# Splitting GpSimd's operations on a butterfly factor from 1024 and 2048 columns into 512

## The chip, the cores and the metric

The kernel runs on the 8 cores of one Trainium2 chip. Each core takes 2 of the 16 sequences and the whole of the weights; nothing passes between the cores. The metric is the device time of the slowest core, in microseconds (us). Each core has a matrix engine (TensorE, PE in the profile), VectorE (DVE), ScalarE (ACT), GpSimd (POOL) and SyncE (SP, which only issues transfers here). Each engine works through its own queue in order and waits on semaphores. SBUF is the memory that all of them work from, and PSUM takes PE's products.

## What is computed

A decoder of two layers on `x` (16, 112, 256) with a context of 375 tokens per sequence: in each layer self-attention, cross-attention and a feed-forward block, each behind a layer norm. What matters here is the feed-forward block of the first layer. It multiplies by `W_exp` and by a butterfly (ten stages that pair a hidden index with the one that differs in one bit), takes a gelu, and goes through a second butterfly and `W_con`:

```
def butterfly(y, weights, dim):
    for stage in range(weights.shape[0]):
        s = 2 ** stage
        nb = dim // (2 * s)
        yr = y.reshape(*lead, nb, 2, s)
        a = yr[..., 0, :]
        b = yr[..., 1, :]
        w = weights[stage].reshape(nb, s, 2, 2)
        na = w[..., 0, 0] * a + w[..., 0, 1] * b
        nb2 = w[..., 1, 0] * a + w[..., 1, 1] * b
        y = jnp.stack([na, nb2], axis=-2).reshape(*lead, dim)
    return y
```

The first layer's cross-attention (16 heads of 16) adds two softmaxes, one over the sequence and one over the context, weighted by a gate per head.

## The kernel before

Both butterflies are linear and do not depend on `x`, so the kernel folds them into the weights. The seven low stages become eight 128x128 matrices. The three high stages (`HIGH` = 3) are applied to the weights themselves, which lie in SBUF as 128 partitions by 8 tiles (`NHT`) by 256 columns (`D`): a high stage multiplies each tile by one weight per partition and adds its partner tile times another.

For the up factor this is `fold_up`, shared by ScalarE (L942, the partner times its weight, into `f_part`) and VectorE (L1356, the tile times its weight plus `f_part`). For the down factor it is `fold_down(j)` on GpSimd, three rounds of four operations: two crossed multiplies of 1024 columns each into `d_part` (L1677), one straight multiply of 2048 columns (L1678), and after a wait for these three (semaphore `d_folded`) one add of 2048 columns (L1680), for which the next round waits. The rounds go back and forth between `d_wcon` (in the tile `pk_down`) and `d_w1` (printed as `d_w`). Behind the third round stand in GpSimd's queue a memset of part of `V` (L1701, `c_ones`) and the quantization of the second layer's weights (L1688 to L1694, `m_weights`). PE takes the folded result in L454, for which it waits until `d_folded` is full.

Beside this, the cross-attention of the first layer runs on PE, ScalarE and VectorE. On VectorE, in the order written out by hand in the body of `vector`: row maxima `negmax` (L1274) and copies of turned scores into `PT` (L1287) from PSUM, then `factors("x", 0)`: `den` times the gate (L1295), its reciprocal (L1302), and a copy that repeats each of the 32 factors 16 times into `wide` (L1304), all three in SBUF alone. Behind it stand `fold_up(1, 0)` and `fold_up(1, 1)`, four L1356 each, which write `f_g`, and then the next maxima and copies. PE turns `wide` in L423. On ScalarE the eight L942 of that round stand behind the exponentials (L916).

The order of all five queues is written out by hand, and a wait holds up all that stands behind it.

Of the kernel before, what the change touches and what calls it, by code (L numbers as in the profile page):

```python
# [17 lines left out]
ALU = mybir.AluOpType  # L18
# [13 lines left out]
NHT = HID // 128  # L32
# [35 lines left out]
def bcast(ap, dim, n):  # L68

    shape = list(ap.shape)  # L70
    shape.insert(dim, n)
    return ap.unsqueeze(dim).broadcast_to(shape)
# [47 lines left out]
def build(nc, a, out):  # L120
    with ExitStack() as ctx:
        def sb(name, shape, dt=F32):
            return ctx.enter_context(nc.sbuf_tensor(name, shape, dt))

        s = Sems(nc, ctx)
# [50 lines left out]
        part = sb("part", [128, 2 * KD * T])  # L176
# [14 lines left out]
        d_part = col["d_low"][:, 0:NHT * D].rearrange("p (t d) -> p t d", t=NHT)  # L191
# [76 lines left out]
        def blocks(ap):  # L268
            return ap.rearrange("p (n e) -> p n e", e=BLK)

        def rounded(engine, sem, done, dst, sc, xr, magic):

            steps = (
                lambda: engine.tensor_tensor(xr, xr, magic, ALU.add),  # L274
                lambda: engine.tensor_tensor(xr, xr, magic, ALU.subtract),
                lambda: engine.tensor_tensor(dst, xr, bcast(sc, 2, BLK), ALU.mult))
            for n, step in enumerate(steps):
                engine.wait_ge(s(sem), done + n)
                step().then_inc(s(sem), 1)
# [1358 lines left out]
        def gpsimd(gp):  # L1638
            def low(name, coef, work, up):


                at, old = 2 * NHT, coef[:, 0:2 * NHT].rearrange("p (t n) -> p t n", t=NHT)
                for i in range(1, LOW):
                    n = 1 << i
                    new = work[:, (i % 2) * 1024:(i % 2) * 1024 + 2 * n * NHT].rearrange("p (t n) -> p t n", t=NHT)
                    c = coef[:, at:at + 2 * n * NHT]
                    at += 2 * n * NHT
                    if i > 1:
                        gp.wait_ge(s(name), i - 1)
                    if up:  # L1650
                        gp.tensor_tensor(new.rearrange("p t (r j) -> p t r j", r=2), bcast(old, 2, 2),  # L1651
                                         c.rearrange("p (t r j) -> p t r j", t=NHT, r=2), ALU.mult).then_inc(s(name), 1)
                    else:
                        gp.tensor_tensor(new.rearrange("p t (n c) -> p t n c", c=2), bcast(old, 3, 2),
                                         c.rearrange("p (t n c) -> p t n c", t=NHT, c=2), ALU.mult).then_inc(s(name), 1)
                    old = new

            def bias(sem, n, b, ap):

                gp.wait_ge(s("n_xn%d" % b), n + 1)  # L1660
                gp.tensor_tensor(X[:, b, :], X[:, b, :], ap[0:T, :], ALU.add).then_inc(s(sem), 1)

            def fold_down(j):

                step = 1 << (HIGH - 1 - j)
                old, new = (d_wcon, d_w1) if j % 2 == 0 else (d_w1, d_wcon)

                def split(ap):
                    return ap.rearrange("p (i c n) d -> p i c n d", c=2, n=step)

                def weight(c):
                    return bcast(d_highc[:, HIGH - 1 - j, :, c], 2, D)

                if j > 0:
                    gp.wait_ge(s("d_folded"), 4 * j)
                for c in range(2):
                    gp.tensor_tensor(split(d_part)[:, :, c], split(old)[:, :, 1 - c], split(weight(1))[:, :, c], ALU.mult).then_inc(s("d_folded"), 1)  # L1677
                gp.tensor_tensor(new[:], old[:], weight(0), ALU.mult).then_inc(s("d_folded"), 1)  # L1678
                gp.wait_ge(s("d_folded"), 4 * j + 3)
                gp.tensor_tensor(new[:], new[:], d_part, ALU.add).then_inc(s("d_folded"), 1)  # L1680

            def m_weights(c):

                src, xr, magic = [w.rearrange("p (n e) -> p n e", e=BLK) for w in (m_all[:, c * FF:(c + 1) * FF], m_xr, m_magic)]
                gp.wait_ge(s("m_scales"), 4 * c + 4)
                if c > 0:
                    gp.wait_ge(s("m_wq"), c)
                gp.tensor_tensor(xr, src, bcast(m_rs[:, c % 2, :], 2, BLK), ALU.mult).then_inc(s("m_xr"), 1)  # L1688
                gp.wait_ge(s("m_powers"), 2 * c + 2)
                gp.tensor_tensor(xr, xr, magic, ALU.add).then_inc(s("m_rounded"), 1)  # L1690
                gp.wait_ge(s("m_rounded"), 2 * c + 1)
                gp.tensor_tensor(xr, xr, magic, ALU.subtract).then_inc(s("m_rounded"), 1)  # L1692
                gp.wait_ge(s("m_rounded"), 2 * c + 2)
                gp.tensor_tensor(src, xr, bcast(m_sc[:, c % 2, :], 2, BLK), ALU.mult).then_inc(s("m_wq"), 1)  # L1694

            def c_ones(b):


                gp.wait_ge(s("x_weighted"), (b + 1) * NU)
                beside = V[:, b, 1:].rearrange("p t (g x) d -> p t g (x d)", x=2)[:, :, :, HD:3 * HD]  # L1700
                gp.memset(beside, 1.0).then_inc(s("v_ones"), 1)  # L1701

            def m_hidden(b, h):
                part, scales = slice(h * FH, (h + 1) * FH), slice(h * FH // BLK, (h + 1) * FH // BLK)
                rounded(gp, f"m_hidden{b}{h}", NQX - 3, blocks(h_q[b][:, part]), t_sc[:, b, scales], blocks(h_xr[b][:, part]), blocks(h_magic[b][:, part]))

            gp.memset(V[:], 0.0).then_inc(s("v_zeros"), 1)
            gp.memset(P[:], 0.0).then_inc(s("p_zeros"), 1)
            gp.wait_ge(s("ld_attn"), 16)
            for b in range(NB):  # L1710
                bias("a_xb", 0, b, col["a_bo"])
            gp.wait_ge(s("ld_up"), 16)
            low("f_low", col["f_low"], f_lowA, True)
            gp.wait_ge(s("ld_xown"), 16)
            for b in range(NB):
                bias("x_xb", 1, b, col["x_bo"])
            gp.wait_ge(s("ld_down"), 16)
            low("d_low", col["d_low"], d_lowA, False)
            gp.wait_ge(s("ld_fbias"), 16)
            gp.tensor_tensor(col["f_bo"], col["f_bo"], col["f_bd"], ALU.add).then_inc(s("f_bias"), 1)  # L1720
            gp.wait_ge(s("d_low"), LOW - 1)
            for j in range(HIGH):
                fold_down(j)
            gp.wait_ge(s("f_bias"), 1)
            c_ones(0)
            m_weights(0)
            m_weights(1)
            m_weights(2)
            bias("f_xb", 2, 0, col["f_bo"])
            m_weights(3)  # L1730
            bias("f_xb", 2, 1, col["f_bo"])
            m_weights(4)
            c_ones(1)
            m_weights(5)
            m_hidden(0, 0)
            m_hidden(0, 1)
            m_hidden(1, 0)
# [155 lines left out]
```

## Time and profile before

| | |
|---|---|
| time, median of 3 runs | 228.21 us (228.11 to 229.07) |
| the profiled execution's own time | 227.95 us |
| span of its slowest core (core 0) | 226.2 us |
| spans of cores 0 to 7 | 226.2, 223.2, 223.4, 223.7, 223.5, 225.7, 223.6, 223.0 us |
| mean granted clock of PE, cores 0 to 7 | 0.962, 0.977, 0.977, 0.977, 0.977, 0.955, 0.969, 0.977 |
| busy, core 0: PE | 183.4 us (81%) |
| busy, core 0: VectorE | 149.3 us (66%) |
| busy, core 0: ScalarE | 112.3 us (50%) |
| busy, core 0: GpSimd | 102.1 us (45%) |
| chain that ended last, by engine | PE 46%, VectorE 21%, ScalarE 10%, DMA 10%, issue 6%, GpSimd 4% |

The span goes from a core's first instruction to its last; the time of an execution is that of the slowest core with what lies around its span, here 227.95 - 226.2 = 1.75 us. An instruction's busy time goes from its start to its end on its engine, and includes what it stands still for once it has been started. The chain is followed back from the last instruction, at each step to what released it.

### The profile page before, as it was taken

Reading aid. Unit: us, or ns where it says so; the run is one execution under the profiler, and the core shown is the slowest. Engines: PE = TensorE matmul, PEld = TensorE weight load, DVE = VectorE, ACT = ScalarE, POOL = GpSimd, SP = SyncE. Lnnn points to the kernel's source line nnn. Section 1 sums busy time; section 2 is a strip of 40 time slices with the busy share of each in tenths; the row PEclk is TensorE's granted clock in tenths of the full one; section 3 lists DMA queues with packets and bytes.
Section 4 is the critical chain, followed back from the end, with each engine's and each line's share of the span. In section 5 each row is a group of like instructions: output and inputs, shape, how many; then the busy total and the mean of one; then the engine's idle time right before and its main releaser. Section 6 shows DMA issues by size and latency. Waiting matters only on the chain.

```text
span 226.2 us, 3833 instructions; the slowest of 8 cores (223.0 to 226.2 us)
## 1 busy us (share of the span) xinstructions
PE 183.4 (81%) x1382; PEld 120.4 (53%) x1382; DVE 149.3 (66%) x317; ACT 112.3 (50%) x361; POOL 102.1 (45%) x72
## 2 busy tenths in 40 slices
PE   0798968799996049868999987798999999897693
PEld 0664743455654034637978654466664565454352
DVE  2223553887879999999766774567555234789970
ACT  3333218566658075353933755635736577542301
POOL 9300199999999602196763910003800610004720
PEclk9999999999999857999999999889999999999889
DMA  6999999000000000000000000000000000000000
GB/s 129 309 338 331 332 353 331 39 0 3 0 3 0 0 1 0 3 0 1 3 1 3 0 0 0 3 0 1 3 0 0 4 0 3 0 3 0 0 13 27
DMA packets 2258, 12.66 MB, mean 56 GB/s; under 512 B 256, under 2 KB 960, under 8 KB 1600
## 3 DMA queue, kind: packets, MB, share of 16 engines
q1 hardware_dynamic: 2096, 12.21, 16.7%
q8 instruction: 11, 0.18, 0.3%
q10 hardware_dynamic: 144, 0.21, 0.3%
q14 instruction: 7, 0.06, 0.1%
HBM read 12.19 MB, written 0.23 MB: 55 GB/s over the span
## 4 chain that ended last, share of the span: by engine, by line
PE 46%; DVE 21%; ACT 10%; DMA 10%; issue 6%; POOL 4%; SPq 2%; ACTq 0%; DVEq 0%; POOLq 0%
DMA pk_up<-up 10%; PE PS L569 5%; PE PS L394 4%; PE PS L657 3%; PE PS L475 3%; PE PS L465 3%; ACT P L916 3%; DVE negmax L1274 3%; PE PS L536 3%; PE PS L585 3%; PE PS L410 2%; POOL f_lowA L1651 2%; PE PS L384 2%; DVE PT L1287 2%; PE PS L431 2%
## 5 line engine op out<-in xcount | busy, mean ns | idle before, releaser
L916 ACT ACTIVATE P<-PS,negmax 112x112 f32<-112x112 f32 x64 | 28.7, 461 | 15.0 <-DVE negmax L1274 9.9
L1690 POOL TENSOR_TENSOR pk_xown<-pk_xown 128x704 f32<-128x704 f32 x6 | 10.1, 1676 | 50.6 <-DVE pk_xown L1452 50.6
L394 PE MATMUL PS<-pk_base,P 112*125 112x112 f32 x128 | 18.5, 285 | 4.8 <-issue 1.6
L394 PEld LDWEIGHTS PS<-pk_base,P 112*125 112x125 f32 x128 | 15.5, 188 | 11.9 <-issue 4.7
L1274 DVE TENSOR_REDUCE negmax<-PS 112x2 f32<-112x224 f32 (+1 forms) x32 | 19.7, 656 | 1.9 <-PE PS L384 1.9
L1287 DVE COPY PT<-PS 125x448 f32<-125x448 f32 x32 | 18.5, 614 | 2.2 <-PE PS L394 2.2
L384 PE MATMUL PS<-K,Q 64*112 64x487 f32 x64 | 18.1, 642 | 0.7 <-ACT P L916 0.6
L1688 POOL TENSOR_TENSOR pk_xown<-pk_fp,m_sc 128x704 f32<-128x704 f32 x6 | 8.4, 1399 | 14.6 <-DVE m_sc L1445 14.3
L274 POOL TENSOR_TENSOR K<-K,V 112x352 f32<-112x352 f32 x3 | 2.7, 889 | 25.8 <-DVE V L1424 25.8
L1015 ACT ACTIVATE PT<-PS 125x896 f32<-125x896 f32 x12 | 10.8, 914 | 4.9 <-PE PS L569 4.9
L916 ACT ACTIVATION_READ_ACCUMULATOR P<-PS,negmax 112x1 f32 x64 | 13.1, 204 | 0.0
L569 PE MATMUL PS<-Q,c_K 64*125 64x448 f32 x48 | 11.4, 574 | 0.0
L304 PE MATMUL PS<-pk_base,xn 112*128 112x112 f32 x20 | 4.1, 299 | 8.1 <-DMA pk_first<-first 6.8
L873 ACT ACTIVATE xnT<-PS 128x224 f32<-128x224 f32 x12 | 4.3, 357 | 12.5 <-PE PS L304 9.8
L1692 POOL TENSOR_TENSOR pk_xown<-pk_xown 128x704 f32<-128x704 f32 x6 | 10.1, 1685 | 0.5
L635 PE MATMUL PS<-pk_up,xnT 128*112 128x352 f32 x32 | 9.8, 459 | 0.0
L423 PE MATMUL PS<-pk_base,wide 112*128 112x112 f32 x12 | 2.4, 318 | 8.8 <-DVE PT L1287 8.8
L867 ACT ACTIVATE logvar<-meanvar,eps 112x1 f32<-112x1 f32 x12 | 3.5, 292 | 12.0 <-DVE meanvar L1198 12.0
L1680 POOL TENSOR_TENSOR d_w<-d_w,pk_down 128x2048 f32<-128x2048 f32 x2 | 9.0, 4514 | 0.2
L657 PE MATMUL PS<-pk_down,d_lowA 128*112 128x256 f32 (+1 forms) x24 | 7.8, 476 | 1.3 <-ACT d_lowA L1045 0.8
L1390 DVE TENSOR_REDUCE negmax<-PS 112x4 f32<-112x448 f32 x8 | 4.9, 622 | 6.1 <-PE PS L509 6.1
L977 ACT ACTIVATE pk_up<-PS,negmax 112x112 f32<-112x112 f32 x24 | 8.2, 365 | 1.5 <-DVE negmax L1390 1.5
(210 smaller groups left out, 475.4 us busy)
## 6 DMA issues: line engine op xcount, KB each, us to landing
pk_fp<-fp SPq DMA_DIRECT2D x1, 2112.0 KB, 34.4
pk_up<-up SPq DMA_DIRECT2D x1, 2084.0 KB, 21.9
pk_down<-down SPq DMA_DIRECT2D x1, 2072.0 KB, 27.5
pk_xown<-xown SPq DMA_DIRECT2D x1, 1282.0 KB, 13.1
pk_rope<-rope SPq DMA_DIRECT2D x1, 1024.0 KB, 29.0
pk_cross<-cross SPq DMA_DIRECT2D x1, 768.0 KB, 14.7
pk_ctx<-ctx SPq DMA_DIRECT2D x1, 750.0 KB, 8.0
pk_xaux<-xaux SPq DMA_DIRECT2D x1, 649.0 KB, 9.8
```

Of the source, the lines that this page charges most:

```text
L384: last = pe.matmul(PS[0:T, bank + i, 0:T + TC], Q[strip(i), b, u // 2, masked(u % 2, j), :], K[strip(i), b, u // 2, :], start=True, stop=True)
L394: last = pe.transpose(PS[0:KT, bank, t * T:(t + 1) * T], P[:, g % 2 + 2 * i, t * KT:(t + 1) * KT], ident[0:T, 0:T])
L569: last = pe.matmul(PS[0:KT, bank + i, 0:R * T], c_K[strip(i), b, m, t * KT:(t + 1) * KT], Q[strip(i), b, m].rearrange("p c t -> p (c t)"), ...
L635: last = pe.matmul(PS[0:T, bank + gu, 0:FH], xnT[:, k, tokens(b)], m_wgu[:, k, gu * FF + h * FH:gu * FF + (h + 1) * FH], start=k == 0, sto ...
L657: last = pe.matmul(PS[0:T, SUMS[b], 0:D], hqT[b][0:n, t, :], m_wdT[0:n, t, :], start=t == 0, stop=t == NTD - 1)
L916: last = act.activation(P[:, r, at:at + n], PS[0:T, bk.at(name) + i, lo:lo + n], ACT.Exp, bias=negmax[:, b, u, r, w:w + 1], accum_out=den[ ...
L1015: act.activation(PT[0:KT, at:at + 2, :], PS[0:KT, bk.at(name):bk.at(name) + 2, 0:R * T], ACT.Exp).then_inc(*bk.read(name))
L1274: last = v.tensor_reduce(negmax[:, b, u, g % 2::2, w], PS[0:T, bank:bank + 2, lo:hi], AX.X, ALU.max, negate=True)
L1287: v.tensor_copy(tiles, PS[0:KT, bk.at(name), 0:(NK + 1) * T].rearrange("p (t q) -> p t q", q=T)).then_inc(*bk.read(name))
L1680: gp.tensor_tensor(new[:], new[:], d_part, ALU.add).then_inc(s("d_folded"), 1)
L1690: gp.tensor_tensor(xr, xr, magic, ALU.add).then_inc(s("m_rounded"), 1)
L1692: gp.tensor_tensor(xr, xr, magic, ALU.subtract).then_inc(s("m_rounded"), 1)
```

## The change

Every GpSimd operation of `fold_down` is cut into operations of 512 columns on 128 partitions. The two crossed multiplies become two each, the straight multiply and the add four each, so a round has 12 operations instead of 4, and the three rounds 36 instead of 12. The semaphore `d_folded` is raised by the last operation of each group, so the waits stay where they were: one ahead of the adds and one ahead of the next round. The arithmetic and the order of the groups are the same.

```
                 for c in range(2):
-                    gp.tensor_tensor(split(d_part)[:, :, c], split(old)[:, :, 1 - c], split(weight(1))[:, :, c], ALU.mult).then_inc(s("d_folded"), 1)
-                gp.tensor_tensor(new[:], old[:], weight(0), ALU.mult).then_inc(s("d_folded"), 1)
+                    for lot in range(2):
+                        part = (slice(None), slice(2 * lot, 2 * lot + 2)) if step == NHT // 2 else (slice(2 * lot // step, (2 * lot + 2) // step), slice(None))
+                        last = gp.tensor_tensor(split(d_part)[:, :, c][(slice(None), *part)], split(old)[:, :, 1 - c][(slice(None), *part)],
+                                                split(weight(1))[:, :, c][(slice(None), *part)], ALU.mult)
+                    last.then_inc(s("d_folded"), 1)
+                for t in range(0, NHT, 2):
+                    last = gp.tensor_tensor(new[:, t:t + 2], old[:, t:t + 2], weight(0)[:, t:t + 2], ALU.mult)
+                last.then_inc(s("d_folded"), 1)
                 gp.wait_ge(s("d_folded"), 4 * j + 3)
-                gp.tensor_tensor(new[:], new[:], d_part, ALU.add).then_inc(s("d_folded"), 1)
+                for t in range(0, NHT, 2):
+                    last = gp.tensor_tensor(new[:, t:t + 2], new[:, t:t + 2], d_part[:, t:t + 2], ALU.add)
+                last.then_inc(s("d_folded"), 1)
```

GpSimd's queue before, from the second round of the fold to the first quantization behind it (the names are the tile written and the tiles read; `x2` is two in a row):

```order
L1677 TENSOR_TENSOR pk_down<-d_w,pk_down 128x2x512 x2
L1678 TENSOR_TENSOR pk_down<-d_w,pk_down 128x2048
L1680 TENSOR_TENSOR pk_down<-pk_down 128x2048
L1677 TENSOR_TENSOR pk_down<-pk_down 128x4x256 x2
L1678 TENSOR_TENSOR d_w<-pk_down 128x2048
L1680 TENSOR_TENSOR d_w<-d_w,pk_down 128x2048
L1701 MEMSET V 125x24x32
L1688 TENSOR_TENSOR pk_xown<-pk_fp,m_sc 128x704
```

The same place with the change:

```order
L1679 TENSOR_TENSOR pk_down<-d_w,pk_down 128x512 x4
L1683 TENSOR_TENSOR pk_down<-d_w,pk_down 128x512 x4
L1687 TENSOR_TENSOR pk_down<-pk_down 128x512 x4
L1679 TENSOR_TENSOR pk_down<-pk_down 128x2x256 x4
L1683 TENSOR_TENSOR d_w<-pk_down 128x512 x4
L1687 TENSOR_TENSOR d_w<-d_w,pk_down 128x512 x4
L1709 MEMSET V 125x24x32
L1696 TENSOR_TENSOR pk_xown<-pk_fp,m_sc 128x704
```

Each row of one or two operations has become four of a quarter or half the size; nothing has changed places. The lines behind the fold are numbered 8 higher.

The other queues are the same in both kernels. VectorE's stands like this around the first `factors`, before and after alike:

```order
L1274 TENSOR_REDUCE negmax<-PS 112x2 x2
L1287 COPY PT<-PS 125x4x112 x2
L1295 TENSOR_TENSOR den<-den,x_gate 112x32
L1302 RECIPROCAL den<-den 112x32
L1304 COPY wide<-den 112x512
L1356 SCALAR_TENSOR_TENSOR f_g<-pk_up 128x257 x8
L1274 TENSOR_REDUCE negmax<-PS 112x2 x2
L1287 COPY PT<-PS 125x4x112 x2
```

## Rows read from the trace of the kernel before

**Rows 1.** Busy tenths in 40 slices of the span, PE of core 0.

```profile
PE   0798968799996049868999987798999999897693
```

**Rows 2.** Chain that ended last, core 0: start us, us, engine, what.

```profile
69.43 2.33 DVE den L1295
...
77.17 3.25 DVE f_g L1356 x8
```

**Rows 3.** Timeline, VectorE, core 0: start us, us, engine, line, operation, out<-in, count.

```profile
69.35 2.40 DVE L1295 TENSOR_TENSOR den<-den,x_gate 112x32 f32<-112x32 f32 x1
...
72.17 5.08 DVE L1304 COPY wide<-den 112x512 f32<-112x512 f32 x1
77.17 3.24 DVE L1356 SCALAR_TENSOR_TENSOR f_g<-pk_up 128x257 f32<-128x257 f32 x8
```

**Rows 4.** Timeline, GpSimd, core 0: the third round of the fold.

```profile
64.38 3.76 POOL L1677 TENSOR_TENSOR pk_down<-pk_down 128x1024 f32<-128x1024 f32 x2
68.09 3.61 POOL L1678 TENSOR_TENSOR d_w<-pk_down 128x2048 f32<-128x2048 f32 x1
71.78 4.51 POOL L1680 TENSOR_TENSOR d_w<-d_w,pk_down 128x2048 f32<-128x2048 f32 x1
76.23 0.73 POOL L1701 MEMSET V<- 125x768 f32 x1
```

**Rows 5.** Timeline, PE, core 0; in brackets idle before, and its releaser.

```profile
82.14 1.01 PE L423 MATMUL PS<-pk_base,wide 112*128 112x112 f32 x4 [8.82 <-DVE PT L1287]
82.95 1.94 PE L454 MATMUL PS<-d_w,d_lowA 128*128 128x256 f32 x4
```

**Rows 6.** Groups by form, GpSimd, core 0: count | busy us, mean ns | idle before.

```profile
L1680 POOL TENSOR_TENSOR d_w<-d_w,pk_down 128x2048 f32<-128x2048 f32 x2 | 9.0, 4514 | 0.2
...
L1677 POOL TENSOR_TENSOR pk_down<-pk_down 128x1024 f32<-128x1024 f32 x4 | 7.5, 1900 | 0.1
L1678 POOL TENSOR_TENSOR d_w<-pk_down 128x2048 f32<-128x2048 f32 x2 | 7.2, 3610 | 0.0
```

**Rows 7.** Timeline, GpSimd and VectorE, core 1.

```profile
70.31 4.53 POOL L1680 TENSOR_TENSOR d_w<-d_w,pk_down 128x2048 f32<-128x2048 f32 x1
...
70.90 4.00 DVE L1295 TENSOR_TENSOR den<-den,x_gate 112x32 f32<-112x32 f32 x1
...
75.73 3.24 DVE L1356 SCALAR_TENSOR_TENSOR f_g<-pk_up 128x257 f32<-128x257 f32 x8
```

**Rows 8.** Timeline, VectorE, core 5.

```profile
76.27 3.24 DVE L1356 SCALAR_TENSOR_TENSOR f_g<-pk_up 128x257 f32<-128x257 f32 x8
```

**Rows 9.** Timeline, VectorE and GpSimd, core 0, 119 to 130 us.

```profile
119.02 0.19 DVE L1445 TENSOR_SCALAR m_sc<-m_sc 128x44 f32<-128x44 f32 x1
...
127.54 1.38 POOL L1694 TENSOR_TENSOR pk_fp<-pk_xown,m_sc 128x704 f32<-128x704 f32 x1
...
128.00 0.97 DVE L1445 TENSOR_SCALAR m_sc<-m_sc 128x44 f32<-128x44 f32 x1
...
128.88 0.73 POOL L1661 TENSOR_TENSOR X<-X,pk_fbias 112x256 f32<-112x256 f32 x1
```

**Rows 10.** Timeline, VectorE and GpSimd, core 0, 100 to 110 us.

```profile
100.24 0.40 DVE L1204 TENSOR_SCALAR xn<-X,meanvar,rstd 112x256 f32<-112x256 f32 x1
...
100.42 1.47 POOL L1688 TENSOR_TENSOR pk_xown<-pk_fp,m_sc 128x704 f32<-128x704 f32 x1
...
108.79 1.39 POOL L1688 TENSOR_TENSOR pk_xown<-pk_fp,m_sc 128x704 f32<-128x704 f32 x1
```

**Rows 11.** Timeline, ScalarE, core 0 and then core 1.

```profile
70.10 3.31 ACT L942 ACTIVATE pk_up<-pk_up 128x257 f32<-128x257 f32 x8
...
71.65 3.31 ACT L942 ACTIVATE pk_up<-pk_up 128x257 f32<-128x257 f32 x8
```

**Rows 12.** Timeline, VectorE, core 0 and then core 1, at about 130 us.

```profile
129.79 0.69 DVE L1372 TENSOR_TENSOR d_w<-PS,pk_base 112x512 f32<-112x512 f32 x1 [0.82 <-PE PS L483]
...
128.35 0.69 DVE L1372 TENSOR_TENSOR d_w<-PS,pk_base 112x512 f32<-112x512 f32 x1 [0.82 <-PE PS L483]
```

## The prediction

> **What bounds the kernel now.** I read the busy slices first, then the chain of waits, and then the timeline of each engine around the hole that these show. In the slices PE is near full except in one place: slice 14 of 40, at about 74 to 79 us, has a 0 [rows 1]. The chain runs through that hole on VectorE: `den` L1295, the copy into `wide` L1304, then eight `f_g` operations L1356 [rows 2]. VectorE does little work there. On core 0 the 32-column multiply takes 2.40 us and the copy of 512 columns 5.08 us [rows 3]. Beside them stand GpSimd's last operations of `fold_down(2)`: L1678 ends at 71.70, L1680 runs 71.78 to 76.29, the memset of `V` ends at 76.96 [rows 4]. The multiply ends 0.05 us behind L1678; the copy ends at 77.25, 0.29 us behind the memset. So an operation of VectorE that takes two operands from SBUF, or copies SBUF to SBUF, stands still while a GpSimd operation that reads SBUF runs. Core 1 shows it too: `den` is asked for at 70.90 and ends at 74.90, with L1680 ending at 74.84 [rows 7].
>
> PE waits for all this: its L423 starts at 82.14 after 8.82 us idle, released by the copy of `PT` L1287 [rows 5], which stands behind the eight `f_g` in VectorE's queue. What sets the end of the stage is thus the end of `f_g`: 77.17 + 3.24 = 80.41 on core 0, 4.12 us behind the end of the fold at 76.29; on core 1 it is 75.73 + 3.24 = 78.97, 4.13 us behind 74.84. A shift here is carried to the end: core 0 is 1.44 us behind core 1 at the end of `f_g`, and still 1.44 us at L1372 (129.79 against 128.35) [rows 12].
>
> **The change, part by part.**
>
> *The fold gets longer.* 12 operations become 36. An operation of 1024 columns takes 1.900 us and one of 2048 takes 3.610 [rows 6], so a column costs 1.710 / 1024 = 1.67 ns and an operation has a fixed part of 0.19. Two in a row take 3.76, not 3.80 [rows 4], an overlap of 0.04, so each added operation costs 0.15. If it overlaps as much again it is 0.11, with no overlap 0.19; I take 0.15, since it is measured on this very line. 24 x 0.15 = 3.6 us (2.6 to 4.6). The fold would end at 79.9 on core 0 and 78.4 on core 1, before anything else slows it. That alone costs nothing: PE asks for the folded factor with L454, at 82.95 [rows 5], and GpSimd's next operation behind the memset, L1688, waits for VectorE.
>
> *The waits get shorter.* VectorE now waits for the end of an operation of 512 columns. By the same figures the spacing is 0.19 + 512 x 1.67 ns - 0.04 = 1.0 us for a multiply; for an add it is (4.514 - 0.19) / 4 + 0.15 = 1.23 us [rows 6].
>
> *Whether VectorE gets in between two GpSimd operations that stand back to back, with no semaphore wait between them, the stretch of the fold does not show.* Two rows elsewhere do, and they differ. At 128 us L1445, a multiply of 44 columns that alone takes 0.19, is asked for at 128.00 and ends at 128.97: L1694 ends at 128.92, and the next operation L1661, which reads SBUF too, had already started at 128.88 [rows 9]. It got in. The copy at 72.17 did not: the memset started at 76.23, before L1680 ended, and the copy came after it [rows 3, 4]. I take the first, since its follower is a two-operand operation like the fold's.
>
> The Trainium skill's page "SBUF — State Buffer" ("SBUF: two separate sides" and "Who interferes with whom") calls this an exclusive lock on a shared pair of ports, which goes to whichever of the two starts first, and is held for the whole instruction. By that rule the copy, asked for four microseconds ahead of the memset, should have gone first; the trace shows it behind. With the rule the sum is the forecast, and with the copy's row it is the first rival.
>
> *What the stall turns into.* The eight `f_g` operations read two SBUF operands each. Before, they ran when the fold was over, 0.40 us apart. Once `den` and the copy are through early, `f_g` meets the fold itself, and each of the eight waits for an operation of GpSimd. On core 0: `fold_down(2)` begins at 64.38 + 2.4 = 66.8, and its operations end at 67.8, 68.8, 69.8, 70.8 (crossed multiplies), 71.8, 72.8, 73.8, 74.8 (straight), 76.15, 77.35, 78.6, 79.85 (adds). `den` (69.35) goes in at 69.8, the copy at 70.8, done at 71.1 instead of 77.25: six microseconds won. But the first `f_g` needs the first four of ScalarE's L942, ready at 70.10 + 3.31 / 2 = 71.76 [rows 11], so it goes in at 72.8. Then one goes in at each of the seven ends from 72.8 to 79.85, and the eighth 0.40 later: 79.85 + 0.29 + 0.40 = 80.55, against 80.41 now. The six microseconds are gone.
>
> *GpSimd waits in turn.* When VectorE has got in, the next GpSimd operation stands a little. One row prices it: L1688 at 100.42 takes 1.47 beside a VectorE operation that runs until 100.64, and 1.39 at 108.79 [rows 10], so 0.08. The upper end is the 0.29 that the copy itself takes [rows 3, 4]. A gain is excluded, since nothing is taken off GpSimd. I take 0.10, near the row. On core 0 seven turns (the copy and six `f_g`) delay the fold by 0.7, so `f_g` ends at 81.25: 0.85 us later than now.
>
> On core 1 everything on GpSimd is 1.45 earlier, but `den` is asked for 1.55 later. Its ends are 71.3, 72.3, 73.3 and then 74.65, 75.9, 77.1, 78.4. `den` goes in at 71.3, the copy at 72.3, and L942 starts at 71.65 [rows 11], so the first `f_g` is ready at 73.3, just at an end. If it misses that end, four go in by 78.4 and four follow at 0.40: 78.4 + 0.29 + 1.6 + 4 x 0.1 = 80.7, 1.7 later than now. If it catches it, a fifth is in: 1.4. I take 1.5. Core 5 has the same pattern 0.54 us later (`f_g` at 76.27 against 75.73) [rows 7, 8].
>
> *The sum.* Core 0 goes from 226.2 to 227.05, core 5 from 225.7 to 227.2, and the others, at 223.0 to 223.7, to at most 225.4. The slowest is core 5, 1.0 us above the span of now. The profiled execution took 227.95, 0.26 under the median of 228.21, so the change is put on the median: 229.2 us. With 0.11 for an added operation and no delay of GpSimd, the slowest core comes out about 0.5 below the median (227.7); with 0.19 and 0.29, about 3 above it (231.2).
>
> **The rivals.**
>
> *1. VectorE does not get in between operations in a row* (the copy's row). It gets in only where GpSimd waits for its own semaphore, as now: behind the eighth and the twelfth operation of each round. Then `den` is through behind the straight multiplies, the copy waits for all four adds and the memset, and `f_g` runs after them, 4.12 us behind the end of the fold as today. The end of the fold is 3.6 later, all of it on the path: 228.2 + 3.6 = 231.8, slower. This decides if the next operation, started 0.04 us before the last one ends, always keeps the port. For it: the copy on core 0. Against it: L1445.
>
> *2. VectorE keeps the port for the whole row of `f_g`* once it is in, as its operations stand back to back too. `f_g` then runs from 72.8 to 76.05 on core 0, and GpSimd stands for 3.2 us, so that its fold ends at about 83.3. Now PE's L454 is the late one: 83.3 instead of 82.95 [rows 5], and the scores behind it in PE's queue with it. 228.2 + 0.4 = 228.6: no change. For it: nothing in the trace beyond the same row of the copy, read the other way round.
>
> *3. The slow stretches of PE's clock fall elsewhere.* Cores 0 and 5 have a mean granted clock of 0.962 and 0.955 and the others 0.969 to 0.977 (table); they are also the two longest, by 2 us or more. If the shifted work meets no such stretch on any core, the slowest is one of the others, at up to 225.4: 0.8 us under now, 227.4; with less delay of GpSimd than I take it could reach 226.8, faster by 0.6%. Against it: three runs within 1 us of each other show that one of eight cores meets it again and again.
>
> **How the numbers follow.** The forecast has 0.60, rival 1 0.18, rival 2 0.12, rival 3 0.10. A measurement of this kernel can tell about 0.5% from no change, here 1.14 us, so 227.07 to 229.35 is "within". The forecast of 229.2 lies just inside it, and its own range of 227.7 to 231.2 reaches well out: I put 0.33 of its 0.60 inside and 0.27 above. Slower is 0.27 + 0.18 = 0.45; faster is the better part of rival 3, 0.06; within is 0.33 + 0.12 + 0.04 = 0.49. The range takes in the forecast with its bounds and the first two rivals, and leaves out rival 3: 227.6 to 232.0.
>
> **What would show it.** Right: `den` and the copy on core 0 take about 0.5 and 0.8 us instead of 2.40 and 5.08; the `f_g` operations last 1.0 to 1.3 us each while the fold runs and 0.47 after it; their end lies about 1 us later than now; the fold takes 3.6 to 4.5 us longer. Rival 1: the copy still ends 0.29 us behind the memset. Rival 2: `f_g` in one run of 3.24 us, with a GpSimd operation beside it that lasts some 3 us longer than its like, and L454 waiting for GpSimd. Rival 3: no core with a mean clock under 0.969. The forecast is wrong if two or more `f_g` pass at one end, or if the GpSimd operations of 512 columns take clearly less than 1.0 us.

## The result and the profile after

The median is 229.63 us in 18 runs, against 228.16 in 18 runs of the kernel before. The ratio is 1.0059, with a 95% interval of 1.0041 to 1.0076; it leaves out the runs above 239 us, 3 of 18 after and 2 of 18 before, in which the chip was in a slower state. So the change costs 1.35 us, a little more than the 0.5% that can be told from no change. The profiled execution took 230.82 us, 1.2 above the median.

The hole is still there. In the slices of PE on core 0, slice 14 is a 0 as before, and slices 15 and 16 are a 2 and a 7 where they were a 4 and a 9 [rows 1]: PE begins again later.

```profile
PE   0889888799996027967999987798999999897683
```

On the timeline of VectorE on core 0 (start us, us, engine, line, operation, out<-in, count; in brackets the idle time before and its releaser), the multiply and the copy have become short, and the eight `f_g` long:

```profile
69.16 0.36 DVE L1295 TENSOR_TENSOR den<-den,x_gate 112x32 f32<-112x32 f32 x1
...
69.95 0.82 DVE L1304 COPY wide<-den 112x512 f32<-112x512 f32 x1
71.66 9.65 DVE L1356 SCALAR_TENSOR_TENSOR f_g<-pk_up 128x257 f32<-128x257 f32 x8 [0.90 <-ACT pk_up L942]
```

Against [rows 3], `den` went from 2.40 to 0.36 us and the copy from 5.08 to 0.82. The copy ends at 70.77 instead of 77.25. But the eight `f_g` went from 3.24 to 9.65, and end at 81.31, where they ended at 80.41. GpSimd's rows beside them are the third round of the fold, to set against [rows 4]:

```profile
66.44 4.04 POOL L1679 TENSOR_TENSOR pk_down<-pk_down 128x512 f32<-128x512 f32 x4
70.44 4.58 POOL L1683 TENSOR_TENSOR d_w<-pk_down 128x512 f32<-128x512 f32 x4
75.09 5.53 POOL L1687 TENSOR_TENSOR d_w<-d_w,pk_down 128x512 f32<-128x512 f32 x4
80.57 0.73 POOL L1709 MEMSET V<- 125x768 f32 x1
```

The last `f_g` begins behind the last add (80.62) and takes 0.47. PE waits for the same things as before [rows 5], 0.9 later on this core; in the row of L454 nothing is waited for, as before:

```profile
83.04 1.01 PE L423 MATMUL PS<-pk_base,wide 112*128 112x112 f32 x4 [9.90 <-DVE PT L1287]
83.84 1.94 PE L454 MATMUL PS<-d_w,d_lowA 128*128 128x256 f32 x4
```

What the added operations cost is read where VectorE doesn't interfere, in the first round. It runs from 40.19 to 53.30, where the next round starts:

```profile
40.19 4.03 POOL L1679 TENSOR_TENSOR pk_down<-pk_down 128x512 f32<-128x512 f32 x4
44.18 4.03 POOL L1683 TENSOR_TENSOR d_w<-pk_down 128x512 f32<-128x512 f32 x4
48.28 4.94 POOL L1687 TENSOR_TENSOR d_w<-d_w,pk_down 128x512 f32<-128x512 f32 x4
53.30 1.04 POOL L1679 TENSOR_TENSOR pk_down<-d_w,pk_down 128x512 f32<-128x512 f32 x1
```

That is 13.11 us. Before, the fold ran on this core from 40.37 to 76.29, 35.92 us or 11.97 a round. So the added operations cost 1.14 a round, 3.4 in all. The fold is now 40.43 us long; the other 1.1 are the turns, in which one operation of VectorE goes in between two of GpSimd and the second of these starts late. Single operations of GpSimd show them (windows of the same timeline, GpSimd, core 0):

```profile
71.62 1.04 POOL L1683 TENSOR_TENSOR d_w<-pk_down 128x512 f32<-128x512 f32 x1
...
72.62 1.22 POOL L1683 TENSOR_TENSOR d_w<-pk_down 128x512 f32<-128x512 f32 x1
73.80 1.22 POOL L1683 TENSOR_TENSOR d_w<-pk_down 128x512 f32<-128x512 f32 x1
...
79.19 1.44 POOL L1687 TENSOR_TENSOR d_w<-d_w,pk_down 128x512 f32<-128x512 f32 x1
```

The multiply at 71.62 follows no turn of VectorE and takes 1.04. Those at 72.62 and 73.80 follow one and take 1.22: a turn costs GpSimd 0.18. The other row of a turn is VectorE's, the second and third `f_g`, 1.2 apart as the multiplies are:

```profile
72.86 2.44 DVE L1356 SCALAR_TENSOR_TENSOR f_g<-pk_up 128x257 f32<-128x257 f32 x2
```

The end of `f_g`, counted from the start of the fold on each core, is the measure that the experiments below use:

| core | 0 | 1 | 2 | 3 | 4 | 5 | 6 | 7 |
|---|---|---|---|---|---|---|---|---|
| before, us | 40.04 | 40.04 | 40.05 | 40.04 | 40.04 | 40.08 | 40.02 | 40.04 |
| after, us | 41.12 | 41.11 | 41.45 | 40.91 | 41.61 | 41.33 | 41.57 | 41.56 |

The mean shift is 1.29 us, and the time moved by 1.35. The shift is carried on whole: the first L1372 starts 49.36 to 49.39 us behind the end of `f_g` on seven of the eight cores, before and after alike (core 5: 49.95 and 49.89).

The slowest core was core 3, with 229.0 us, and not by the turns alone. Its fold started 2.9 us later than in the execution before (42.46 against 39.52), because the load of `pk_down` landed late. And between 140 and 150 us its PE ran with a granted clock of 0.83. Here are GpSimd's timeline on core 3, and the windows of core 3 and core 0 (busy us and count of PE, PEld, VectorE, ScalarE, GpSimd; then granted clock, DMA share, GB/s):

```profile
36.49 0.24 POOL L1654 TENSOR_TENSOR d_lowA<-pk_down 128x32 f32<-128x32 f32 x1 [2.24 <-DMA pk_down<-down]
```

```profile
140.00:150.00 10.00, 8.25 (x50) 4.84 (x49) 3.89 (x8) 5.96 (x33) 0.00 (x0) 0.83 0.01 2
...
140.00:150.00 10.00, 8.60 (x62) 5.36 (x62) 5.21 (x10) 7.34 (x37) 0.00 (x0) 1.00 0.01 2
```

Cores with the lower clock there take 96.2 to 96.5 us from L1372 to the end of their span, the others 94.0 to 95.0. After, these were cores 3 to 7; before, cores 0 and 5. One execution of each doesn't show that the change put them there, and the other runs on record speak against it as the main cause. A mean granted clock of 0.963 or less stands at 72 of 120 cores in the 15 runs of the changed kernel behind the ratio, and at 240 of 440 in 55 such runs of the kernel before, taken with the experiments. Cores above that clock are 1.25 us longer with the change (225.35 against 224.10 on the mean), and cores at or below it 0.8 us (226.71 against 225.91). So the cost is there at either clock, and the shift of `f_g` accounts for most of it.

### The profile page after: what moved, and what is told of

Same layout as the page of the kernel before. It is cut to its first block, busy times and chain, and to the rows that moved or that the text cites. A ratio compares the mean times of both kernels' runs of the same rounds, so it can differ in the third digit from the quotient of the medians.

```text
span 229.0 us, 3857 instructions; the slowest of 8 cores (224.5 to 229.0 us)
## 1 busy us (share of the span) xinstructions
PE 186.7 (82%) x1382; PEld 121.7 (53%) x1382; DVE 149.9 (65%) x317; ACT 112.4 (49%) x361; POOL 106.9 (47%) x96
## 4 chain that ended last, share of the span: by engine, by line
PE 56%; DVE 23%; ACT 12%; issue 4%; DMA 2%; POOL 1%; SPq 0%; ACTq 0%; DVEq 0%
PE PS L569 5%; DVE f_g L1356 4%; PE PS L394 4%; ACT P L916 4%; PE PS L657 3%; PE PS L317 3%; PE PS L475 3%; PE PS L465 3%; DVE negmax L1274 3%; PE PS L310 3%; PE PS L585 3%; PE PS L536 2%; PE PS L410 2%; PE PS L384 2%; ACT pk_up L942 2%
## 5 line engine op out<-in xcount | busy, mean ns | idle before, releaser
L1356 DVE SCALAR_TENSOR_TENSOR f_g<-pk_up 128x257 f32<-128x257 f32 x8 | 10.3, 1356 | 1.0 <-ACT pk_up L942 1.0
L1687 POOL TENSOR_TENSOR d_w<-d_w,pk_down 128x512 f32<-128x512 f32 x8 | 10.5, 1342 | 0.2
## 6 DMA issues: line engine op xcount, KB each, us to landing
pk_down<-down SPq DMA_DIRECT2D x1, 2072.0 KB, 30.6
```

The source lines that it names most:

```text
L1356: last = v.scalar_tensor_tensor(out=new[:, t, :], in0=old[:, t, :], scalar=f_highc[:, j, t, 0:1], in1=f_part[:, t, :], op0=ALU.mult, op1=A ...
L1687: last = gp.tensor_tensor(new[:, t:t + 2], new[:, t:t + 2], d_part[:, t:t + 2], ALU.add)
```

## The experiments

**Which part costs, which part gains.** Theory A is the forecast's account: turns at the third round, and 0.15 us for every added operation. Cutting only the last round keeps the turns and a third of the added operations:

```
+                if j == HIGH - 1:
+                    for c in range(2):
+                        for lot in range(2):
...
+                else:
+                    for c in range(2):
+                        gp.tensor_tensor(split(d_part)[:, :, c], split(old)[:, :, 1 - c], split(weight(1))[:, :, c], ALU.mult).then_inc(s("d_folded"), 1)
...
```

> Only the third round of the fold is cut into operations of 512 columns; rounds one and two are as before. Theory A (VectorE takes one turn at each end of a GpSimd operation, and what the change loses is the fixed part of the added operations): 8 added operations x 0.15 = 1.2 us instead of 3.6, so f_g ends 0.6 to 1.0 us earlier than before, and the kernel takes 0.7 us less than before (227.4, ratio about 0.997). Theory B (the fixed parts are free, the loss is that GpSimd and VectorE hold each other up turn by turn in the last round): as slow as the full change, 1.3 us over before (ratio 1.006).

Measured: 0.998 (0.9958 to 1.0002), `f_g` 39.3 to 39.9 behind the start of the fold (core 0, 40.3), the fold 37.2 to 37.9 long. Theory B, 1.006, is out. A had the size too large: `f_g` ends 0.1 to 0.75 earlier than the 40.04 of before, and on core 0 later, not 0.6 to 1.0 earlier. So the gain in the third round about pays for what the cuts there cost. The opposite, the cuts in rounds one and two only (`if j < HIGH - 1` in the same place):

> Rounds one and two are cut into operations of 512 columns, the third is as before. Theory A: 16 added operations x 0.15 = 2.4 us on the end of the fold, with nothing won in return, and f_g still ends 4.1 us behind the fold: 2.4 us over before (230.6, ratio 1.010). Theory B: as before (ratio 1.000).

Measured: 1.0066 (1.0031 to 1.0101), which rules out B; A's 1.010 lies at the end of the interval. On cores 0, 1, 4 and 6 `f_g` ended at 41.7 to 42.3, as A has it. On cores 2, 3, 5 and 7 it ended at 37.0, which neither theory had. Core 2, VectorE and then GpSimd:

```profile
71.10 3.38 DVE L1304 COPY wide<-den 112x512 f32<-112x512 f32 x1
74.40 3.25 DVE L1356 SCALAR_TENSOR_TENSOR f_g<-pk_up 128x257 f32<-128x257 f32 x8
```

```profile
74.28 7.75 POOL L1695 TENSOR_TENSOR d_w<-d_w,pk_down 128x2048 f32<-128x2048 f32 x1
```

The copy got in at GpSimd's semaphore wait ahead of the add, all eight `f_g` followed it in one row, and the add stood for them: 7.75 us instead of 4.51. That is the prediction's second rival, in another kernel.

**Is it the port?** Here "port" stands for what only one of the two engines has at a time. In the changed kernel, the eight `f_g` are replaced by a reduction over one element, which takes one operand. It leaves out the multiply and the add of that stage of the factor.

```
                 for t in range(4 * lot, 4 * lot + 4):
+                    if j == 1:
+                        last = v.tensor_reduce(new[:, t, :], old[:, t, :].unsqueeze(2), AX.X, ALU.max)
+                        continue
```

> The changed kernel, with the eight f_g operations of the first of the two VectorE rounds replaced by reductions over a dimension of one, which read one SBUF tensor and write the same 257 columns (the multiply and the add of that stage are left out). Theory A (f_g stands still because of its second SBUF operand): no waits, f_g ends about 2 us behind ScalarE's L942 (75 on core 0 instead of 81.3), the GpSimd operations beside it are not lengthened, PE then waits for the end of the fold at about 80, and the kernel takes 2 to 4 us less than the changed one (ratio to before 0.988 to 0.997). Theory D (any VectorE operation on SBUF waits for GpSimd's there): the operations still take 1.0 to 1.3 us each, and the time is that of the change (ratio 1.006).

Measured: 0.9925 (0.9893 to 0.9957). On core 0 the eight run from 71.50 to 74.49, in the middle of the fold, and none waits for GpSimd:

```profile
71.50 1.41 DVE L1357 TENSOR_REDUCE f_g<-pk_up 128x257 f32<-128x257 f32 x4 [0.87 <-ACT pk_up L942]
```

So the wait goes with `f_g`'s own operation, which reads two operands, and not with every VectorE operation on SBUF. The run changes the kind of operation along with the number of operands, and the number isn't all: the copy into `wide` reads one and waits as well [rows 3]. The Trainium skill's page "SBUF — State Buffer" ("Who interferes with whom") says that a VectorE operation with two SBUF inputs contends with a GpSimd operation that reads SBUF, and that a `tensor_reduce` never does on this chip; these rows agree.

**Let the fold wait instead.** The kernel before, with one wait: the third round's add stands until `f_g` is through.

```
                 gp.wait_ge(s("d_folded"), 4 * j + 3)
+                if j == HIGH - 1:
+                    gp.wait_ge(s("f_op2"), 2)
                 gp.tensor_tensor(new[:], new[:], d_part, ALU.add).then_inc(s("d_folded"), 1)
```

> The kernel before, with one wait added on GpSimd: ahead of the add of the third round it waits until VectorE has finished the eight f_g. Theory A: f_g then runs at 0.40 us apiece and ends 2.4 us (core 1) to 4.6 us (core 0) earlier than before; the add starts behind it and the fold ends at about 80.4 to 81.2 instead of 74.8 to 76.3, near the 81.5 to 82.95 at which PE asked for it. So most of the gain is given back to PE's wait for the fold: 0.3 to 1.5 us under before (ratio about 0.996). Theory C (what is late behind f_g hangs on the fold's end alone): no change or slower, since the fold ends 5 us later.

Measured: 0.9897 (0.9866 to 0.9928), 226.26 us: faster than both kernels, and by more than the 0.996 of theory A. `f_g` ends 35.4 to 38.3 behind the start of the fold. The fold is now the late one, by some 2 us; core 0, GpSimd and PE:

```profile
77.36 4.51 POOL L1682 TENSOR_TENSOR d_w<-d_w,pk_down 128x2048 f32<-128x2048 f32 x1 [5.82 <-DVE f_g L1356]
```

```profile
81.92 2.08 PE L454 MATMUL PS<-d_w,d_lowA 128*128 128x256 f32 x4 [1.96 <-POOL d_w L1682]
```

Two attempts to win back these 2 us failed. In one, only the second half of that add waits:

```
+                    gp.tensor_tensor(new[:, 0:4], new[:, 0:4], d_part[:, 0:4], ALU.add)
+                    gp.wait_ge(s("f_op2"), 2)
+                    gp.tensor_tensor(new[:, 4:8], new[:, 4:8], d_part[:, 4:8], ALU.add).then_inc(s("d_folded"), 1)
```

> As the kernel in which the fold gives way (ratio 0.990), but the add of the third round is cut in two of 1024 columns, and only the second half waits for f_g. There PE waited 2.0 us for GpSimd at L454 on the cores looked at. If that wait sets the end, the fold ends up to 2.2 us earlier and the time falls to a ratio of 0.981 to 0.987; if the first half holds up the copy and f_g as much as it saves, the ratio stays at 0.990.

Measured: 0.9894 (0.9867 to 0.9922), the same as with the whole add. In the profiled execution L454 no longer waits, and the first L1372 starts at 126.5 to 127.8 us, against 127.0 to 129.2 in `fold_gives_way`. The end gives it back: on seven cores the rest takes 96.3 to 96.5 us, where it took 94.0 to 94.9, and these seven have the lower clock (0.83 or 0.84) somewhere from 130 to 150 us, where no core of `fold_gives_way` has it. Core 0, with the half add and then with the whole one:

```profile
130.00:140.00 10.00, 8.42 (x42) 4.93 (x41) 4.54 (x11) 3.91 (x20) 0.00 (x0) 0.83 0.01 2
```

```profile
130.00:140.00 10.00, 7.98 (x46) 5.53 (x47) 6.41 (x14) 4.82 (x18) 0.05 (x1) 1.00 0.00 0
```

In the other, PE takes the scores ahead of the folded factor:

```
             turn_factors("x", 0)
-            fold_down(0)
             x_scores(1, 5)
+            fold_down(0)
```

> As the kernel in which the fold gives way (ratio 0.990), and on PE the scores behind it (L384) go ahead of L454, which waits for the fold. If PE's wait of 2.0 us for the fold is what is late there, the scores start 4 us earlier, VectorE and ScalarE have them sooner, and the ratio falls to 0.982 to 0.987; if the chain goes through VectorE's second round of the up factor anyway, it stays at 0.990.

Measured: 1.0006 (0.9971 to 1.0041); the whole gain is lost, which neither expectation had. L454 starts at 80.8 to 84.1 us (80.3 to 82.5 in `fold_gives_way`), and PE's clock stays low for longer: between 90 and 100 us it is 0.84 to 0.86 on seven cores, where in `fold_gives_way` it is 1.00 on seven and 0.85 on one. Core 2 here, and then there:

```profile
90.00:100.00 10.00, 8.08 (x34) 5.03 (x35) 8.79 (x16) 4.45 (x14) 3.68 (x3) 0.84 0.01 2
```

```profile
90.00:100.00 10.00, 7.67 (x38) 4.75 (x36) 9.64 (x18) 5.04 (x15) 4.97 (x4) 1.00 0.01 2
```

PE is busier there and gets fewer matmuls done (34 against 38).

**Why the copy went behind the memset.** The kernel before, with the memset of `V` moved behind the next quantization, so that nothing follows the add in a row:

```
-            c_ones(0)
             m_weights(0)
+            c_ones(0)
```

> The kernel before, with GpSimd's memset of V (L1701) moved behind the first quantization, so that nothing follows the add of the third round at once. Theory M (the copy into wide came after the memset because it needs a write port that the memset held): where the copy is asked for during the add, it ends 0.29 us behind the add instead of 0.96, f_g ends 3.45 us behind the add instead of 4.12, and the time is 0.2 to 0.7 us under before (ratio 0.997 to 0.999). Otherwise the copy still ends about 1 us behind the add and the time is that of before (1.000).

This one is judged by its trace alone. Where the copy is asked for during the add (cores 0, 3, 4, 5), `f_g` ends at 39.35 to 39.41 instead of 40.04; on the other four at 40.00 to 40.04. Core 0, GpSimd and VectorE:

```profile
71.05 4.51 POOL L1680 TENSOR_TENSOR d_w<-d_w,pk_down 128x2048 f32<-128x2048 f32 x1
```

```profile
71.44 4.40 DVE L1304 COPY wide<-den 112x512 f32<-112x512 f32 x1
```

The copy now ends 0.28 behind the add, not behind the memset. An `f_g` isn't held up in this way: the last one of the changed kernel on core 0 runs beside the memset (80.57 to 81.30) and takes its 0.47.

**When does a row of `f_g` keep the port?** It did in `split_first_rounds`, and in the changed kernel it took turns. First, the third add of the kernel before is held until the reciprocal, so that VectorE is at work when the add asks:

```
+                if j == HIGH - 1:
+                    gp.wait_ge(s("x_rden"), 1)
                 gp.tensor_tensor(new[:], new[:], d_part, ALU.add).then_inc(s("d_folded"), 1)
```

> The kernel before, with one wait added on GpSimd: ahead of the add of the third round it waits for the reciprocal of den (L1302), so that the copy into wide is just ahead of the add. It tells what GpSimd's whole add of 2048 columns does beside eight f_g that follow the copy at once, as seen on cores 2, 3, 5 and 7 of the run with rounds one and two cut (add 7.75 us). Theory K (VectorE keeps the port for its whole row when it has it as the add starts): on cores where f_g does not wait for ScalarE, f_g runs in one row of 3.2 us, the add takes 7.7 us, and the time is about that of the kernel in which the fold gives way (ratio 0.990). Theory T (strict turns): the first or second f_g waits for the whole add of 4.5 us, f_g ends no earlier than before (ratio 1.000).

Measured: 0.9974 (0.9941 to 1.0008), with two kinds of core. On 0, 5, 6 and 7 the row kept the port, and the add took 7.87; on 1 to 4, where `f_g` had first waited 0.95 to 1.47 for ScalarE, the add went first. The former have spans of 220.7 to 222.7, the latter of 223.1 to 225.8, and the slowest core decides. Is it the length of the add? The same kernel with that add in 512 columns:

```
+                if j == HIGH - 1:
+                    for t in range(0, NHT, 2):
+                        last = gp.tensor_tensor(new[:, t:t + 2], new[:, t:t + 2], d_part[:, t:t + 2], ALU.add)
+                    last.then_inc(s("d_folded"), 1)
```

> The kernel before with its third-round add behind the reciprocal, as in add_behind_reciprocal, but in four operations of 512 columns. It asks why the eight f_g kept a whole add standing there for 3.26 us and yet take turns with GpSimd in the changed kernel. Theory S (the length of the GpSimd operations decides: short ones get their turn): on cores where f_g follows the copy without a break, f_g takes turns, one for each add, so four f_g last 1.0 to 1.5 us each, and the first add is no longer than 1.7 us. Theory O (what counts is who was running when the other asked: an add that asks while VectorE's row already runs stands until the row has a break): f_g stays one row of 3.26 us there and the first of the four adds takes about 1.23 + 3.3 = 4.5 us.

And the changed kernel with its last add whole:

```
+                if j < HIGH - 1:
+                    for t in range(0, NHT, 2):
+                        last = gp.tensor_tensor(new[:, t:t + 2], new[:, t:t + 2], d_part[:, t:t + 2], ALU.add)
+                else:
+                    last = gp.tensor_tensor(new[:], new[:], d_part, ALU.add)
```

> The changed kernel with the add of the third round in one operation of 2048 columns again; multiplies and the first two rounds stay cut. The eight f_g are then in the middle of their turns with the 512-column multiplies when the long add comes, behind its semaphore wait. Theory S (length decides): the add of 2048 columns, once it meets a row of f_g that runs, stands for the rest of the row: f_g is through in one row from there, and the add takes 4.5 + 0.4 for each f_g left (up to 7 us); f_g ends 36.5 to 38 us behind the start of the fold, the fold 42 to 43. Theory O (turns go on as they began): the add takes its turn behind one f_g, the next f_g stands 4.5 to 5 us, and the rest follow at 0.40 each, beside the memset: f_g ends 41 to 42.5 behind the start of the fold. Time: 0.99 to 1.00 of before by S, 1.003 to 1.01 by O.

In the first, `f_g` took turns on every core, but on none did it follow the copy without a break, so it tells nothing of the length; its time is a single run. The second gave 1.0065 (1.004 to 1.0089), with `f_g` at 41.1 to 41.8: the long add took its turn in the middle of the row, at 4.56 us, and one `f_g` stood for 4.72. So length isn't it. The next thing to try is how the row began. From `fold_gives_way`:

```
-                    gp.wait_ge(s("f_op2"), 2)
+                    gp.wait_ge(s("f_op2"), 1)
```

> As fold_gives_way, but the add of the third round waits for the first four of the eight f_g, not for all. It asks while the fifth f_g runs, beside a row that had the port to itself from its start; on most cores ScalarE has put a break between the copy and this row, so the copy is not what began it. Theory R (a row of f_g that meets the add while it runs, having begun on a free port, keeps it to its end): f_g stays one row of 3.3 us on all cores, the add lasts 5.8 to 6.2 us (4.51 and the rest of the row), the end of f_g and of the fold are those of fold_gives_way within 0.2 us: 0.99 of before. Theory C (only a row that follows the copy without a break keeps the port; otherwise f_g and GpSimd take turns): on the cores with a break behind the copy the add gets in behind the fifth f_g at about 4.7 us, f_g lasts 7.5 to 8.5 us there, and ends 39.5 to 41 us behind the start of the fold: 1.00 of before.

Measured: 1.0058 (1.0037 to 1.0079), above the 1.00 of theory C, whose rows are there on all eight cores. Core 1, where the row follows the copy (0.09 before its end), VectorE and GpSimd:

```profile
71.56 0.43 DVE L1304 COPY wide<-den 112x512 f32<-112x512 f32 x1
71.90 3.26 DVE L1356 SCALAR_TENSOR_TENSOR f_g<-pk_up 128x257 f32<-128x257 f32 x8
```

```profile
73.72 5.81 POOL L1682 TENSOR_TENSOR d_w<-d_w,pk_down 128x2048 f32<-128x2048 f32 x1 [2.63 <-DVE f_g L1356]
```

Core 0, where ScalarE put a break between them:

```profile
72.20 0.43 DVE L1304 COPY wide<-den 112x512 f32<-112x512 f32 x1
74.04 7.51 DVE L1356 SCALAR_TENSOR_TENSOR f_g<-pk_up 128x257 f32<-128x257 f32 x8 [1.42 <-ACT pk_up L942]
```

```profile
75.86 4.61 POOL L1682 TENSOR_TENSOR d_w<-d_w,pk_down 128x2048 f32<-128x2048 f32 x1 [4.13 <-DVE f_g L1356]
```

Cores 1, 2, 4 and 7 are like core 1, the others like core 0. On core 1 the add asks in the middle of the row and stands to its end; on core 0 it gets in at the next `f_g`.

The two kinds of core differ in one thing more. On cores 0, 3, 5 and 6 the fifth `f_g` starts 0.03 to 0.04 us behind the end of ScalarE's last L942, so ScalarE releases the row in its middle too; on the other four that L942 had ended 0.46 us or more before. But a row also gives way where there is no such release. On core 4 of `split_last_round` the row begins after a break of 1.03, a GpSimd add asks during its first `f_g`, and the second `f_g`, which waits for no semaphore, stands for the add (windows of VectorE's timeline and of GpSimd's):

```profile
73.58 0.49 DVE L1356 SCALAR_TENSOR_TENSOR f_g<-pk_up 128x257 f32<-128x257 f32 x1 [1.03 <-ACT pk_up L942]
...
73.98 1.50 DVE L1356 SCALAR_TENSOR_TENSOR f_g<-pk_up 128x257 f32<-128x257 f32 x1
```

```profile
73.65 1.54 POOL L1688 TENSOR_TENSOR d_w<-d_w,pk_down 128x512 f32<-128x512 f32 x1
```

So a release in the middle isn't needed for a row to give way. Whether it is the copy that lets a row keep the port, or only the unbroken start, isn't shown: every unbroken row began with the copy, and every other was released by ScalarE.

## Why the prediction was right or wrong

*The mechanism held.* `den` and the copy took 0.36 and 0.82 us (about 0.5 and 0.8 forecast), the `f_g` 1.26 to 1.48 beside the fold and 0.47 after it, one at each end of a GpSimd operation. On core 0 they ended at 81.31; the forecast was 81.25. That it is so near is luck: the fold began 0.18 us earlier on this core than in the execution before (40.19 against 40.37), which made up for turns that cost more than forecast. The six microseconds won at the copy went where the prediction put them.

*The added operations:* 3.6 us forecast, 3.4 measured.

*The delay per turn was mis-sized.* The prediction took 0.10 for GpSimd's delay in a turn, near the 0.08 of [rows 10]. It is 0.18 between operations in a row. The row that it leaned on is of an operation behind a wait, and where the fold has a wait (75.09, first of the four adds), the delay is 0.05: 1.32 against 1.27 undisturbed. On core 0, seven turns cost 1.1 instead of 0.7. That made the shift on core 0 1.08 and not 0.85, counted from the start of the fold. The sum put the slowest core 1.0 later than before; the shift is 1.29 on the mean, and the time moved by 1.35. The likeliest side, "within 0.5%", missed with it: 0.59%, just outside.

*The table of cores was wrong.* The sum let core 5 end last with +1.5 and the other cores at 225.4 at most. In fact each core's shift depends on where VectorE stands against the fold in that execution: a row of `f_g` that starts 30.6 us into the fold (core 3) ends 0.87 later, one that starts 31.5 us into it (cores 0 and 1) 1.08 and 1.07, and one that starts 33.6 to 34.1 us into it (cores 4, 6, 7) 1.52 to 1.57. The prediction had worked out both patterns, at 0.85 and 1.5, but fixed them to cores. Which core ends last depends on the load and on the clock, and both fell otherwise.

*Rival 1* fell: the copy got in between operations in a row. The row that spoke for it, the copy behind the memset, is a matter of the memset, as `memset_behind_weights` shows.

*Rival 2* didn't happen here. The prediction gave it 0.12, with "nothing in the trace" for it, but later runs show what it describes. On every core of the changed kernel ScalarE put 0.39 to 1.02 us between the copy and `f_g`; how the cut operations would fare beside an unbroken row wasn't seen. Where the row is unbroken (cores 0, 5, 6, 7 of `add_behind_reciprocal`), `f_g` ends 35.4 us behind the start of the fold, 4.6 earlier than before, and L454 waits 1.7 to 2.1 for GpSimd, as the rival has it.

*Rival 3* put the low clock elsewhere and hoped for a gain. It did fall elsewhere in the profiled execution, on five cores instead of two, but no gain came of it: the fastest of the 18 runs took 228.68 us, against 227.43 before.

## What to carry to other kernels

Cutting a long operation doesn't shorten the work that two engines do through one port: the short operations of the other engine get in sooner, the next ones take turns, and every cut has its fixed cost (here 0.14 us, 24 times). Look at what follows the waiting operation in its queue, for it inherits the stall. Better let the engine with slack wait: one semaphore wait ahead of GpSimd's last add gave 1.0%, where the cuts lost 0.6%.

## What the runs showed of the hardware that was not expected

- *A row that began with the copy and went on without a break kept the port for the operations behind it.* A GpSimd add that asked during such a row stood to the row's end (5.81 and 7.75 to 7.87 us instead of 4.51); rows that began with `f_g` after a break gave way at their next operation. The Trainium skill's page "SBUF — State Buffer" ("SBUF: two separate sides") has a lock held for one whole instruction by whichever of the two starts first. That fits the turns; it doesn't fit these rows, where the add asked ahead of the `f_g` that went first, and the measurement decides. What makes it so, the copy or the unbroken start, wasn't tried.
- *A memset directly behind a GpSimd add kept out a copy that had been asked for 4 us before it*; a GpSimd multiply in that place, in the changed kernel, let it in. It cost 0.65 us on the cores where the copy waited.
- *One stretch at the lower clock goes with about 1.5 us.* Cores with a granted clock of 0.83 to 0.85 over 10 us somewhere from 130 to 150 us, or as much spread over both halves (a part of it at 1.2 instead of 2.4 GHz), took about 1.5 us longer from L1372 to their end than most others. It came on two cores before, five after, and seven in `half_add_gives_way`, where it took back what was won. What calls it up stays open.
